# Adding the routed results inside the next layer's keys, and scoring both head units of the first layer side by side

## The chip, the cores and the metric

One core of a Trainium2 chip runs the whole program. The metric is the device time of one execution in microseconds (us); lower is better. Durations of single instructions come from one profiled execution.

## What is computed

Four layers, each with cross attention to a context of 77 positions and then a feed-forward part, both added to x through a gate tanh(g). x is 4 × 512 tokens by 128 features in float32; every attention normalises x first. Cut to what matters here:

```
x = x + tanh(g_xattn[0]) * L0_xattn(layernorm(x), ctx)       # 16 heads of 8
x = x + tanh(g_ffn[0])   * L0_ffn(layernorm(x))              # shared GEGLU + best of 8 experts
x = x + tanh(g_xattn[1]) * L1_xattn(ctx, layernorm(x), mask) # 16 heads of 8, relative bias
x = x + tanh(g_ffn[1])   * L1_ffn(layernorm(x))              # shared + best of 8 experts
x = x + tanh(g_xattn[2]) * L2_xattn(layernorm(x), ctx, mask) # 16 heads of 64
x = x + tanh(g_ffn[2])   * L2_ffn(layernorm(x))              # butterfly, dense
x = x + tanh(g_xattn[3]) * L3_xattn(layernorm(x), ctx)       # 8 heads of 16, rotary
x = x + tanh(g_ffn[3])   * L3_ffn(layernorm(x))              # best 2 of 16 experts

def L0_ffn(x):                       # L1_ffn is of the same form
    idx = argmax(x @ Wg)             # the expert of each token
    return geglu(x, shared) + geglu(x, expert[idx])
```

## The kernel before

x stays on the chip as 16 tiles of 128 tokens. The program names the layers l = 0 to 3; the text says first to fourth layer. It is written engine by engine (TensorE = PE, VectorE = DVE, ScalarE = ACT, GpSimd = POOL, and SP, which issues DMAs); the order on each engine is the order of the code, and engines meet at counting semaphores. A list of phases is run by all of them. Per layer these are `keys` (keys and values of the context), `attention`, and in the first and second layer `shared` part 0 (shared feed-forward for tokens of groups 0 to 2, a group being four tiles, together with the routing of tokens to experts), `routed` (24 tiles of tokens sorted by expert) and `shared` part 1 (group 3, while POOL gathers the experts' results back). Between most phases stands a barrier: each engine waits until all five have ended the phase.

`keys`: PE multiplies the context by the weights into PSUM, and the DVE and ACT write the arrays that attention reads. In the first two layers `keys` holds 16 blocks of 77 columns per batch, one for each head; a block is kT with all rows but the head's 8 set to zero (`heads8` selects them), so that a product over all 128 rows gives one head's scores. `key_blocks` and ACT's copies write them, the value blocks (DVE, L1439) hold the values with a head's mask. The third layer has its own `keys_phase2`: value products and key products (L665), the subtraction on the query weights (L1384), 16 groups of products of values with the output weights (L679, copied by DVE at L1388 and ACT in turns) and 16 heads of products of keys with query weights (L691, copied at L1391). PSUM limits how far PE runs ahead.

`shared` part 1 ends on the DVE with the last update of x (`new_x`, L1735) and then, for each group of four tiles, `add_routed` (L1748): wait for the four gathers of the group, x += gate × gathered rows, and the statistics of the four tiles (L1750). The next phase `keys` begins with `stats_phase` (L1369, mean and variance of all tiles), from which POOL makes 1/std (L1956 to L1960); the attention starts with it.

`attention` of the first layer: 16 heads in two units of 8 heads, 616 score columns each, as two halves of 308 in two PSUM banks. For each tile PE does, for each unit: scores (`score`, L730), transposing of the probabilities (L744), product with the values (`attend`, L770); and once a tile the transpose of the normalised x (L704), the queries (L710), the transpose of the output (L777), the output weights (`project`, L784) and, from the fifth tile on, the router's inputs (L742, L696) of a tile four before. The DVE takes the row maximum and subtracts it (`shift`), ACT takes the exponential (L1124) and copies transposed tiles (L1138, L1145), POOL sums 1/std. `second_norm` on ACT (L1210) writes the router's normalised input. The order on PE in a turn of the loop, in the code before:

```
transpose_probs(t, 0, p, start)
normalised(t + 2, k)
attend(t - 1, 1, 1, False)
queries(t + 2, k)
score(t + 1, 1, 1, 1 - k, False)
transpose_probs(t, 1, p + 1, False)
out_transpose(t - 1, 1 - k)
attend(t, 0, 0, start)
project(t - 1)
score(t + 2, 0, 0, k, False)
```

`score` for a unit waits until the unit before the last has been shifted. `routes` (DVE) and `routes_tail` (PE) in `shared` part 0 rank the tokens within their experts, while the shared products go on beside them.

## Time and profile before

| | |
|---|---|
| median of 3 runs | 937.58 us (935.57 to 938.06) |
| profiled execution, its own time | 937.71 us |
| its span in the trace | 935.9 us |
| PE busy | 749.0 us (80%) |
| PE weight loads busy | 622.0 us (66%) |
| DVE busy | 535.9 us (57%) |
| ACT busy | 447.5 us (48%) |
| POOL busy | 422.0 us (45%) |

The span runs from the first to the last instruction in the trace; the execution's own time also holds what lies around it. Busy shares are means over stages of different kinds.

### The profile page before, as it was taken

The page shows a single profiled execution, that of the slowest core. Times are in us where ns is not written, and L with a number is a line of the kernel's source. Part 1 is how long each engine was busy: PE and PEld are TensorE (multiplying, and loading weights), DVE is VectorE, ACT ScalarE, POOL GpSimd, SP SyncE. Part 2 cuts the span into 40 slices and gives each one's busy share as a digit, 9 for nine tenths or more (in the row PEclk, how much of TensorE's full clock was granted, in tenths as well). Part 3 has the DMA queues.
Part 4 walks back from the last instruction along what each step waited for, and adds up shares of the span by engine and source line. Part 5 has one row for each costly group of instructions (what it writes and reads, how often), then busy time and mean ns, then how long its engine had stood idle before and what let it go on. Part 6 is the DMA issues. An engine that isn't in the chain of part 4 may idle for free. (4 is left out here: it accounts for less than half of the span.)

```text
span 935.9 us, 16371 instructions
## 1 busy us (share of the span) xinstructions
PE 749.0 (80%) x4974; PEld 622.0 (66%) x4975; DVE 535.9 (57%) x1466; ACT 447.5 (48%) x1431; POOL 422.0 (45%) x603
## 2 busy tenths in 40 slices
PE   4899998799937999987997479999695899408940
PEld 3688874699726888845885367777464687308940
DVE  5576754266455999843443556777424476673524
ACT  4466652133325666661442159999432676104520
POOL 2567754399564555334003404555432022175255
PEclk9899999899978999999999699999798799657975
DMA  9951107234124000031111021000411000015642
GB/s 283 263 159 53 62 12 235 85 113 131 40 58 97 1 2 1 1 108 48 51 53 40 23 73 45 1 2 2 124 42 30 2 1 2 0 48 168 173 116 81
DMA packets 91959, 66.18 MB, mean 71 GB/s; under 512 B 21220, under 2 KB 82823, under 8 KB 91895
## 3 DMA queue, kind: packets, MB, share of 16 engines
q1 hardware_dynamic: 82500, 45.64, 17.8%
q0 software_dynamic: 6992, 18.63, 6.1%
q10 hardware_dynamic: 2402, 1.12, 0.4%
q8 instruction: 33, 0.54, 0.2%
q14 instruction: 32, 0.25, 0.1%
HBM read 46.02 MB, written 16.81 MB: 67 GB/s over the span
## 5 line engine op out<-in xcount | busy, mean ns | idle before, releaser
L1138 ACT ACTIVATE probsT<-psum 128x640 f32<-128x640 f32 x112 | 88.2, 788 | 62.3 <-PE psum L744 61.9
L730 PE MATMUL psum<-keys,qT 128*128 128x308 f32 x320 | 103.8, 452 | 2.6 <-DVE qT L1500 0.9
L1936 POOL DMA_INDIRECT xn_all<-sorted_out,pos x48 | 46.3, 964 | 112.4 <-DMA sorted_out<-y_out 78.4
L1782 DVE TENSOR_TENSOR hid<-hid,psum 128x256 f32<-128x256 f32 (+1 forms) x88 | 42.2, 502 | 87.5 <-ACT hid L1271 87.4
L2050 POOL DMA_INDIRECT sorted_in<-xn_all,pos x64 | 62.3, 973 | 59.4 <-DVE pos L1713 21.1
L1007 PE MATMUL psum<-xnT,region_r 128*128 128x128 f32 (+1 forms) x672 | 87.9, 285 | 0.1
L1007 PEld LDWEIGHTS psum<-xnT,region_r 128*128 128x128 f32 (+1 forms) x672 | 81.9, 196 | 2.3 <-DVE hid L1782 1.7
L1271 ACT ACTIVATE hid<-psum 128x256 f32<-128x256 f32 (+1 forms) x88 | 37.0, 448 | 81.7 <-PE psum L1007 81.7
L1132 ACT ACTIVATE probs<-psum,row_max 128x77 f32<-128x77 f32 x256 | 72.7, 469 | 3.1 <-DVE row_max L1472 3.1
L730 PEld LDWEIGHTS psum<-keys,qT 128*128 128x128 f32 x320 | 58.8, 204 | 18.5 <-issue 5.9
L1483 DVE TENSOR_REDUCE row_max<-psum 128x8 f32<-128x616 f32 x64 | 51.2, 799 | 25.0 <-PE psum L730 22.1
L770 PE MATMUL psum<-region_a,probsT 128*128 128x72 f32 (+1 forms) x480 | 62.0, 276 | 0.6 <-DVE x L1354 0.6
L770 PEld LDWEIGHTS psum<-region_a,probsT 128*128 128x128 f32 x480 | 57.9, 191 | 1.2 <-DVE x L1354 1.1
L1944 POOL TENSOR_SCALAR tile_var<-tile_mv 128x1 f32<-128x1 f32 x80 | 17.9, 224 | 77.4 <-DVE tile_mv L1350 77.0
L1943 POOL COPY mean_var<-tile_mv 128x1 f32<-128x1 f32 x48 | 9.1, 190 | 95.7 <-DVE tile_mv L1350 95.7
L744 PE MATMUL psum<-ident,probs 128*128 128x128 f32 x320 | 48.0, 282 | 3.3 <-POOL probs L2022 2.5
L744 PEld LDWEIGHTS psum<-ident,probs 128*128 128x128 f32 x320 | 38.2, 145 | 17.2 <-POOL probs L2022 9.7
L1946 POOL TENSOR_TENSOR rstd<-tile_var,minus_half 128x1 f32<-128x1 f32 x80 | 45.8, 573 | 6.7
L1998 POOL TENSOR_TENSOR region_a<-region_c,region_a 128x1232 f32<-128x1232 f32 x16 | 41.3, 2583 | 12.8 <-DVE psum L1480 7.2
L1758 DVE TENSOR_TENSOR keys<-keys,psum 128x512 f32<-128x512 f32 (+1 forms) x28 | 19.1, 684 | 47.0 <-ACT keys L1256 47.0
L1472 DVE TENSOR_REDUCE row_max<-psum 128x8 f32<-128x616 f32 x48 | 38.4, 799 | 12.3 <-PE psum L730 11.2
L1132 ACT ACTIVATE region_c<-psum,row_max 128x77 f32<-128x77 f32 x128 | 43.7, 602 | 0.0
(291 smaller groups left out, 1953.9 us busy)
## 6 DMA issues: line engine op xcount, KB each, us to landing
region_b<-in_L_ffn_up_weights POOLq DMA_DIRECT2D x9, 512.0 KB, 4.0
keys<-in_L_ffn_down_weights POOLq DMA_DIRECT2D x9, 512.0 KB, 4.2
region_a<-in_L_ffn_W SPq DMA_DIRECT2D x2, 2048.0 KB
sorted_in<-y_out SPq DMA_DIRECT2D x2, 2048.0 KB, 13.1
region_c<-sorted_in SPq DMA_DIRECT2D x16, 256.0 KB, 2.8
sorted_out<-region_c SPq DMA_DIRECT2D x16, 256.0 KB, 2.5
xin<-sorted_in SPq DMA_DIRECT2D x48, 64.0 KB, 1.8
sorted_out<-y_out SPq DMA_DIRECT2D x48, 64.0 KB, 1.6
```

What stands on the lines that cost most here:

```text
L730: last = mm(o, q[:, :], keys[:, at_k:at_k + UW // 2], start=True, stop=True)
L744: last = tr(psum[:, TRANSPOSED + i * P:TRANSPOSED + (i + 1) * P], P_SLOTS[l][k][:, c:c + P], ident[:, :])
L770: last = mm(bank(OUT, h * w, (h + 1) * w), pT, values[l][:, ds(b * (units * NC * w) + (h * NC + i) * w, w)], start=i == 0, stop=i == NC - 1)
L1007: last = mm(bank(2 * w + k, (i * C + c) * P, (i * C + c + 1) * P, parts=cn), up_now[k][:, (2 * i + w) * F + c0:(2 * i + w) * F + c0 + cn], ...
L1132: last = run(P_SLOTS[l][k][:, i * SK:(i + 1) * SK], bank(2 * (k % 2) + i // 4, (i % 4) * SK, (i % 4 + 1) * SK), ACT.Exp, bias=row_max[k][: ...
L1138: last = run(probsT[k][:, :], psum[:, TRANSPOSED:TRANSPOSED + TW], ACT.Copy)
L1483: nc.vector.reduce_max(row_max[p][:, :].rearrange("p (a h) -> p a h", a=2), src, AX.X).then_inc(s["row_max_done"], 1)
L1782: last = tt(hid[k][0:parts, a:b], hid[k][0:parts, a:b], bank(2 + k, a, b, parts=parts), ALU.mult)
L1936: pool.indirect_dma_start((keys if c else xn_all)[:, t * D:(t + 1) * D], None, sorted_out[l][c], bass.IndirectOffsetOnAxis(ap=pos[c][:, t: ...
L1946: tt(rstd[:, ds(t, 1)], tile_var[k][:, :], minus_half[:, 0:1], ALU.pow).then_inc(s["rstd_ready"], 1)
L1998: tt(bias1_masked[t % 2].rearrange("p (h k) -> p h k", k=SK), bias1[:, q * 2 * UW:(q + 1) * 2 * UW].rearrange("p (h k) -> p h k", k=SK), m ...
L2050: pool.indirect_dma_start(sorted_in[c], bass.IndirectOffsetOnAxis(ap=pos[c][:, t:t + 1], axis=0), xn_all[:, t * D:(t + 1) * D], None).then ...
```

## The change

1. **The joins.** No barrier stands any more between `shared` part 1 and the next `keys` (first to second layer, second to third). `add_routed` is now part of the DVE's `keys_phase` and stands between its pieces: in the second layer behind each batch's value blocks; in the third behind the value copies, ahead of groups 6 and 12, and ahead of head 4. The aggregate of the statistics follows the last add. Key products may start before the last update of x, up to what its PSUM banks allow (a wait for `x_new` stands then); the second layer's kT goes to another PSUM bank, its values to another place in `region_a`. ACT copies the repeated context of the second layer in four pieces behind the activations of `shared` part 1. POOL moves `down_T` ahead of the gathers. SP's four loads of the relative bias now wait only for the last shared products.
2. **First layer's attention.** `keys` holds 8 blocks per batch instead of 16: rows 0 to 63 of a block carry a head of unit 0, rows 64 to 127 one of unit 1 (`half_heads`, the sum of the two halves of `heads8`). `scores_of_both` makes both units' scores with four products over 64 rows, alternating between the row halves, and waits for both shifts of the tile before. PE, ACT and DVE have a new order for this layer.
3. **The tail of the routing.** In `routes_tail` the second shared product stands behind the last logits, ACT does its last second norm ahead of the first activation, and the DVE's two gatings are moved.

```diff
-            barriers.append(before if kind == "attention" and l in STREAMED else before + 1)
+            joined = (kind == "attention" and l in STREAMED) or (kind == "shared" and part_ == 1)
+            barriers.append(before if joined else before + 1)
...
-        values = {0: region_b, 1: region_a[:, 8192:12288], 3: region_a}
+        values = {0: region_b, 1: region_a[:, 9216:13312], 3: region_a}
...
+                    sp.wait_ge(s["up_psum"], z["up_psum"])
...
+                    if l == 1 and b == 1:
+                        pe.wait_ge(s["x_new"], before["x_new"])
...
+                pe.wait_ge(s["reloaded"], RELOADED_2)
                 for j in range(16):
+                    if j == 4:
+                        pe.wait_ge(s["x_new"], before["x_new"])
...
+                def scores_of_both(t):
+
+                    pe.wait_ge(s["qT_sbuf"], z["qT_sbuf"] + t + 1)
+                    if t:
+                        pe.wait_ge(s["scores_shifted"], z["scores_shifted"] + 2 * t)
+                    at_k = t // QT * UW
+                    for half in range(2):
+                        for h in range(2):
+                            rows_h = slice(64 * h, 64 * h + 64)
+                            last = mm(bank(2 * h + half, 0, UW // 2), qT[t % 2][rows_h, :],
+                                      keys[rows_h, at_k + half * (UW // 2):at_k + (half + 1) * (UW // 2)], start=True, stop=True)
+                            if half:
+                                last.then_inc(s["scores_psum"], 1)
 
...
+                        elif l == 0:
+                            transpose_probs(t, 0, 2 * k, start)
+                            if exists(t - 2, TILES):
+                                project(t - 2)
+                            if exists(t + 1, TILES):
+                                scores_of_both(t + 1)
+                            if exists(t + 2, TILES):
+                                if exists(t - 2, TILES):
+                                    new_x_read(t - 2)
+                                normalised(t + 2, k)
+                            if exists(t - 1, TILES):
+                                attend(t - 1, 1, 1, False)
+                            if exists(t + 2, TILES):
+                                queries(t + 2, k)
+                            transpose_probs(t, 1, 2 * k + 1, False)
+                            attend(t, 0, 0, start)
+                            if exists(t - 1, TILES):
+                                if exists(t + 2, TILES):
+                                    queries_read(t + 2)
+                                else:
+                                    new_x_read(t - 2)
+                                out_transpose(t - 1, 1 - k)
...
                 up(0, 0)
-                up(0, 1)
...
+                up(0, 1)
...
-                n, sel = (8, heads16) if l == 3 else (16, heads8)
+                n, sel = {0: (HG, half_heads), 1: (16, heads8), 3: (8, heads16)}[l]
...
+                        elif l == 0:
+                            probs_copy(t, 0, 0)
+                            if exists(t + 2, TILES):
+                                normalised(t + 2, k)
+                                queries(t + 2, k)
+                            if exists(t + 1, TILES):
+                                exps(t + 1, 0, 2 - 2 * k)
+                            probs_copy(t, 1, 1)
+                            if exists(t + 3, TILES):
+                                layer_norm(t + 3, 1 - k)
+                            if exists(t - 1, TILES):
+                                out_copy(t - 1)
+                            if exists(t - 3, TILES):
+                                second_norm(l, t - 3, z)
+                            if exists(t + 1, TILES):
+                                exps(t + 1, 1, 3 - 2 * k)
...
+                        if kind == "shared" and part == 1 and l == 0:
+                            last = run(repeated[:, c * UW:(c + 1) * UW].rearrange("p (h k) -> p h k", k=SK),
+                                       ctxT[:, c * SK:(c + 1) * SK].rearrange("p (h k) -> p h k", h=1).to_broadcast([P, HG, SK]), ACT.Copy)
+                            if c == B - 1:
+                                last.then_inc(s["repeated"], 1)
...
+            def add_routed(l, g, before):
+
+                dve.wait_ge(gathered[g], 64 * (l + 1))
+                if g == GROUPS - 1:
+                    dve.wait_ge(s["x_new"], before["x_new"])
+                cols_g = slice(g * 512, (g + 1) * 512)
+                link(nc.vector.scalar_tensor_tensor(x[:, cols_g], xn_all[:, cols_g], tanh_g[:, 4 + l:5 + l], x[:, cols_g], ALU.mult, ALU.add))
+                for t in range(4 * g, 4 * g + 4):
+                    last = nc.vector.bn_stats(stats[:, 6 * t:6 * t + 6], x[:, t * D:(t + 1) * D])
+                if g == GROUPS - 1:
+                    link(last)
+                    stats_phase(l + 1, 0)
...
+                    add_routed(1, 0, before)
...
+                        if j in (6, 12):
+                            add_routed(1, j // 6, before)
...
+                        if h == 4:
+                            add_routed(1, 3, before)
+                            nc.vector.memset(xn_all[:, :].rearrange("p (t e) -> p t e", e=D)[:, :, 0:1], 1.0)
...
+                    if l == 1:
+                        add_routed(0, b, before)
...
+                        elif l == 0:
+                            if exists(t - 2, TILES):
+                                new_x(t - 2, k)
+                            if exists(t + 1, TILES):
+                                shift(t + 1, 0, 2 - 2 * k, early and t == 0)
+                            if exists(t - 1, TILES):
+                                scale_out(t - 1, 1 - k)
+                            if exists(t + 1, TILES):
+                                shift(t + 1, 1, 3 - 2 * k, early and t == 0)
...
+                gate_hid(0)
...
-                gate_hid()
+                gate_hid(1)
...
-                if kind == "shared" and part == 1:
-                    for g in range(GROUPS):
-                        add_routed(g)
...
+                    if l == 0:
+                        nc.gpsimd.tensor_copy(down_T[:, :], down_result).then_inc(s["down_moved"], 1)
                     gather(l, 0, z["y_pairs"])
-                    if l == 0:
-                        nc.gpsimd.tensor_copy(down_T[:, :], down_result)
```

On PE, one turn of the loop of the first layer's attention (`normalised` L704, `queries` L710; ident is a transpose), before:

```order
L742 MATMUL psum<-ident,xn_all 128x128 [waits xn2_ready,probsT_sbuf,probs_ready]
L744 MATMUL psum<-ident,probs 128x128 x5
L704 MATMUL psum<-ident,xin 128x128 [waits xn_ready,x_new]
L770 MATMUL psum<-region_b,probsT 128x72 [waits probsT_sbuf]
...
L710 MATMUL psum<-xnT,wq 128x128 [waits xnT_sbuf]
L730 MATMUL psum<-keys,qT 128x308 [waits scores_shifted,qT_sbuf]
...
L744 MATMUL psum<-ident,probs 128x128 [waits probsT_sbuf,probs_ready]
...
L777 MATMUL psum<-ident,out_n 128x128 [waits out_scaled,qT_sbuf]
L696 MATMUL psum<-router_w,region_c 128x8 [waits router_in,out_scaled,probsT_sbuf]
L770 MATMUL psum<-region_b,probsT 128x72 x5
L784 MATMUL psum<-wo,outT 128x128 [waits outT_sbuf]
```

and with the change, from the transpose of the router's input on:

```order
L766 MATMUL psum<-ident,xn_all 128x128 [waits xn2_ready,probsT_sbuf,probs_ready]
L768 MATMUL psum<-ident,probs 128x128 x5
L808 MATMUL psum<-wo,outT 128x128 [waits outT_sbuf]
L752 MATMUL psum<-keys,qT 128x308 [waits scores_shifted,qT_sbuf]
...
L714 MATMUL psum<-ident,xin 128x128 [waits xn_ready,x_new]
L794 MATMUL psum<-region_b,probsT 128x72 [waits probsT_sbuf]
...
L720 MATMUL psum<-xnT,wq 128x128 [waits xnT_sbuf]
L768 MATMUL psum<-ident,probs 128x128 [waits probsT_sbuf,probs_ready]
...
L706 MATMUL psum<-router_w,region_c 128x8 [waits router_in,out_scaled,probsT_sbuf]
L794 MATMUL psum<-region_b,probsT 128x72 x5
L801 MATMUL psum<-ident,out_n 128x128 [waits out_scaled,qT_sbuf]
```

The scores of both units stand together right behind the projection (which now is one tile later), and the transpose of out_n closes the turn, directly ahead of the transpose that waits for xn2_ready.

On the DVE, from the last update of x to the heads of the third layer's keys, before:

```order
L1735 SCALAR_TENSOR_TENSOR x<-psum,tanh_g,x 128x512 [waits y_psum]
L1748 SCALAR_TENSOR_TENSOR x<-xn_all,tanh_g,x 128x512 [waits gathered0]
...
L1748 SCALAR_TENSOR_TENSOR x<-xn_all,tanh_g,x 128x512 [waits gathered1]
...
L1748 SCALAR_TENSOR_TENSOR x<-xn_all,tanh_g,x 128x512 [waits gathered2]
...
L1748 SCALAR_TENSOR_TENSOR x<-xn_all,tanh_g,x 128x512 [waits x_new,gathered3]
...
L1369 BN_AGGR mean_var<-stats 128x2 [waits phase_done]
...
L1380 TENSOR_SCALAR region_c<-psum,colk 128x308 [waits kv_psum] x8
L1384 TENSOR_TENSOR region_a<-region_a 128x8x127
...
L1388 COPY region_a<-psum 77x4x128 [waits kv_psum] x8
L1391 TENSOR_SCALAR keys<-psum 128x4x77 [waits kv_psum] x8
```

and with the change:

```order
L1842 SCALAR_TENSOR_TENSOR x<-psum,tanh_g,x 128x512 [waits y_psum]
...
L1465 TENSOR_SCALAR region_c<-psum,colk 128x308 [waits kv_psum] x8
L1451 SCALAR_TENSOR_TENSOR x<-xn_all,tanh_g,x 128x512 [waits gathered0]
...
L1470 TENSOR_TENSOR region_a<-region_a 128x8x127
...
L1476 COPY region_a<-psum 77x4x128 [waits kv_psum] x3
L1451 SCALAR_TENSOR_TENSOR x<-xn_all,tanh_g,x 128x512 [waits gathered1]
...
L1476 COPY region_a<-psum 77x4x128 [waits kv_psum] x3
L1451 SCALAR_TENSOR_TENSOR x<-xn_all,tanh_g,x 128x512 [waits gathered2]
...
L1476 COPY region_a<-psum 77x4x128 [waits kv_psum] x2
L1482 TENSOR_SCALAR keys<-psum 128x4x77 [waits kv_psum] x2
L1451 SCALAR_TENSOR_TENSOR x<-xn_all,tanh_g,x 128x512 [waits x_new,gathered3]
...
L1442 BN_AGGR mean_var<-stats 128x2 [waits dve_chain]
```

The four adds have moved from ahead of the phase into it, and the aggregate (L1369, now L1442) from its beginning to behind the second pair of heads; what waits for phase_done is gone between them.

## Rows read from the trace of the kernel before

**Rows 1.** Windows: from:to, length, busy us (count) of each engine, clock, DMA.
```profile
core 0: us, PE busy (x) PEld busy (x) DVE busy (x) ACT busy (x) POOL busy (x), PEclk, DMA share, GB/s
22.00:32.00 10.00, 7.44 (x15) 4.39 (x16) 2.04 (x4) 3.41 (x10) 6.50 (x11) 0.51 1.13 327
70.00:120.00 50.00, 50.00 (x359) 44.23 (x358) 34.75 (x93) 31.54 (x75) 38.00 (x67) 1.00 0.16 54
...
450.00:460.00 10.00, 9.50 (x79) 8.77 (x79) 4.56 (x12) 4.17 (x16) 0.00 (x0) 1.00 0.19 53
```

**Rows 2.** Page, costliest groups: busy, mean ns; idle before, what ended it.
```profile
L1936 POOL DMA_INDIRECT xn_all<-sorted_out,pos x48 | 46.3, 964 | 112.4 <-DMA sorted_out<-y_out 78.4
```

**Rows 3.** Timeline at the third layer's keys: start, duration, operation, [idle before <-what ended it].
```profile
511.48 0.75 DVE L1735 SCALAR_TENSOR_TENSOR x<-psum,tanh_g,x 128x512 f32<-128x512 f32 x1 [3.04 <-PE psum L935]
...
512.23 1.47 POOL L1936 DMA_INDIRECT xn_all<-sorted_out,pos  x1 [0.30 <-issue]
...
525.22 0.75 DVE L1748 SCALAR_TENSOR_TENSOR x<-xn_all,tanh_g,x 128x512 f32<-128x512 f32 x1 [3.32 <-DMA xn_all<-sorted_out,pos]
...
526.96 10.48 PE L665 MATMUL psum<-ctxT,region_a 128*128 128x308 f32 x32 [15.52 <-SPq L542]
...
533.78 1.21 DVE L1384 TENSOR_TENSOR region_a<-region_a 128x1016 f32<-128x1016 f32 x1
...
537.74 2.61 PE L679 MATMUL psum<-region_a,region_c 64*77 64x128 f32 x32
538.87 0.69 DVE L1388 COPY region_a<-psum 77x512 f32<-77x512 f32 x1 [3.67 <-PE psum L679]
...
548.83 4.38 PE L691 MATMUL psum<-region_c,region_a 64*128 64x308 f32 x31
...
549.29 4.11 DVE L1391 TENSOR_SCALAR keys<-psum 128x308 f32<-128x308 f32 x8
...
554.04 0.60 DVE L1333 TENSOR_SCALAR xin<-x,mean_var,rstd 128x127 f32<-128x127 f32 x2
```

**Rows 4.** Timeline at the second layer's keys.
```profile
264.66 0.75 DVE L1735 SCALAR_TENSOR_TENSOR x<-psum,tanh_g,x 128x512 f32<-128x512 f32 x1 [3.93 <-PE psum L935]
...
266.10 0.87 DVE L1750 BATCH_NORM_STATS2 stats<-x 128x6 f32<-128x128 f32 x4
...
275.25 0.75 DVE L1748 SCALAR_TENSOR_TENSOR x<-xn_all,tanh_g,x 128x512 f32<-128x512 f32 x1 [3.27 <-DMA xn_all<-sorted_out,pos]
...
276.96 7.96 SPq L538 DMA_DIRECT2D region_c<-rel_dram  x4
...
277.02 1.17 DVE L1369 BATCH_NORM_AGGREGATE mean_var<-stats 128x2 f32<-128x6 f32 x16
...
278.94 1.44 DVE L1425 TENSOR_TENSOR keys<-kT,heads 128x1232 f32<-128x1232 f32 x1
...
281.82 0.89 DVE L1439 TENSOR_TENSOR region_a<-psum,row_head 128x320 f32<-128x320 f32 x2 [1.45 <-PE psum L641]
282.06 0.29 POOL L1960 TENSOR_SCALAR minus_mean<-minus_mean 128x16 f32<-128x16 f32 x1
...
287.95 0.88 ACT L1150 ACTIVATE xin<-x,minus_mean,rstd 128x128 f32<-128x128 f32 x2
```

**Rows 5.** Timeline in the first layer: its keys, one tile of attention, its drain.
```profile
15.50 1.86 PE L641 MATMUL psum<-wv,region_r 128*128 128x128 f32 x7 [2.46 <-DVE region_b L1439]
...
88.88 1.20 PE L730 MATMUL psum<-keys,qT 128*128 128x308 f32 x4
...
89.08 0.35 DVE L1354 SCALAR_TENSOR_TENSOR x<-psum,tanh_g,x 128x128 f32<-128x128 f32 x1 [0.59 <-PE psum L784]
...
89.91 0.27 PE L742 MATMUL psum<-ident,xn_all 128*128 128x128 f32 x1
...
95.65 0.35 DVE L1354 SCALAR_TENSOR_TENSOR x<-psum,tanh_g,x 128x128 f32<-128x128 f32 x1 [0.59 <-PE psum L784]
...
134.22 0.30 PE L777 MATMUL psum<-ident,out_n 128*128 128x128 f32 x1 [0.77 <-DVE out_n L1514]
...
134.73 0.87 ACT L1210 ACTIVATE xn_all<-x,minus_mean,rstd 128x128 f32<-128x128 f32 x2
```

More of the change, by code:

```diff
@@ L874, in attention_phase @@
                 else:
+                    if l == 0:
+                        project(last - 1)
                     attend(last, 1, 1, False)
@@ L1740, in new_x @@
                             tile_stats(t, t % 2, z["stats_done"] + t)
-                def add_routed(g):
-                    dve.wait_ge(gathered[g], 64 * (l + 1))
-                    if g in groups:
-                        dve.wait_ge(s["x_new"], z["x_new"] + g - groups[0] + 1)
-                    cols_g = slice(g * 512, (g + 1) * 512)
-                    link(nc.vector.scalar_tensor_tensor(x[:, cols_g], xn_all[:, cols_g], tanh_g[:, 4 + l:5 + l], x[:, cols_g], ALU.mult, ALU.add))
-                    for t in range(4 * g, 4 * g + 4):
-                        nc.vector.bn_stats(stats[:, 6 * t:6 * t + 6], x[:, t * D:(t + 1) * D])
                 def gate_hid(g, c):
```

53 lines of the change are left out of this document (32 added, 21 removed).

## The prediction

> **What bounds the kernel now.** I read the windows of the first layer's attention (l=0) first: from 70 to 120 us TensorE (PE) is busy for 50.00 of 50 us at a granted clock of 1.00, the DVE for 34.75 [rows 1]. In that attention only less PE work, or an order that PE waits in, moves the time. The page's group of the gathers then shows what POOL does at the seams between layers: 48 indirect DMAs of 964 ns [rows 2], and POOL stands idle 112.4 us before them for results still to be stored. Third come the two seams in time order. Behind the second layer (l=1) the last DVE update of the shared FFN starts at 511.48, the last gather lands at 525.22, PE begins the keys of the third layer (l=2) only at 526.96, having waited 15.52 us for the barrier, and that layer's attention begins at 554.04 [rows 3]. Behind the first layer the same points are 264.66, 275.25, 277.02 and 287.95 [rows 4]. Between them PE and most of the DVE do nothing, and this is the idle time that the joins go for. Last, one tile of the first layer's attention, from one update of x to the next: 95.65 − 89.08 = 6.57 us [rows 5].
>
> **Join before the third layer's keys.** Nothing of the keys is removed; it starts 14 us sooner and the four adds move into it. I walk the DVE. An add with its statistics is 0.75 + 0.87 = 1.62 [rows 3, 4]. From the barrier (526.96) to the end of the weight subtraction (533.78 + 1.21) the DVE took 8.03, of which 1.17 was the aggregate that now comes later [rows 3, 4]: 6.86, plus the first add 1.62, from 511.48 + 0.75 = 512.23 on, gives 520.7. PE is no later: 12 of the 16 key and value products come after x_new, and 16 took 10.48, so 7.9, to 520.1, and an ACT copy of some 0.5. Then 16 groups of products as before, 548.83 − 537.74 = 11.1 [rows 3], to 531.8. The DVE copies 8 of them at 0.69 and makes two adds, 5.5 + 3.2 = 8.7, inside those 11.1. Heads: PE takes 4.38 for 31 records of 32, 0.28 a head, so head 4 at 532.9; there add 3 (1.62) and the aggregate (1.17), to 535.7; the six remaining DVE copies at 4.11 / 8 = 0.51 and what follows them (549.29 + 4.11 to 554.04 before, 0.64) to 539.4. POOL's chain for rstd, from the aggregate's end at 277.02 + 1.17 = 278.19 to 282.06 + 0.29, took 4.16 [rows 4]: 539.9, which ends last, and 540.0 with a hand-over of 0.1 (an estimate). 554.04 − 540.0 = **−14.0**. Gathers come in groups of four, each 0.964 + 0.30 of issue [rows 2, 3], 5.1 a group: they land at 515.2, 520.2 and 525.2 and are wanted from about 524.9, 529.0 and 532.9. So no gather is waited for, with at least 7.7 to spare. The bounds: −15 if the 0.6 between engines goes, −11 if PE's products run at the low clock after the gather wait (16 took 10.48 though 31 shorter ones took 4.38). The transfers of the rearranged weights (SP, 16 of 24 after the groups begin) move with the groups and keep their distance to the attention.
>
> **Join before the second layer's keys.** The work on the DVE from 265.41 (264.66 + 0.75): mask and kT copy 0.75 (from 278.19 to 278.94), key blocks 2 × 1.44, value blocks 4 × 0.89, adds 4 × 1.62, aggregate 1.17, together 14.8, to 280.3; with POOL's 4.16, 284.4, and a hand-over, 284.6 [rows 4]. Before, PE, ACT and DVE ended together only at 287.95. That is −3.3. The last gather landed at 275.25 and its add is now wanted at 265.41 + 0.75 + 2.88 + 3.56 + 4.86 = 277.5, 2.2 later; the copy of down_T (0.62) that now goes ahead of the gathers on POOL takes at most that from it, 1.6 left. ACT's copies (5.11 for 16 heads before; the repeated context in four pieces behind the gelus) lie in the gather time. PE stands without work for longer before that attention than it did (its value products now come earlier, between the adds), so I give back 1.0 for small products at the lower clock. An estimate: in 22 to 32, at 0.51 granted, PE has gaps at a similar start [rows 1]. **−2.3**, bounds −4 and +1. The four bias loads (SP issues them in 7.96 us [rows 4]) leave the keys and run beside the gathers; there they can cost what the gathers' 1.6 does not cover: a rival below. SP's later loads behind them (the next router) are wanted much later.
>
> **First layer's keys.** PE waited 2.46 for the DVE's value block, which stood behind a key block of 1.44 that is now 0.72 [rows 4, 5]; the POOL and ACT ends move less: **−0.5** (0 to −1.0).
>
> **First layer's attention.** Scores of both units now come from four products over 64 rows each, the two halves of the array side by side. Before: a unit's four records start at 88.88 and the next product at 89.91, 1.03, so 2.06 a tile. Products over 64 rows in alternating halves already exist in the third layer's heads: 31 records in 4.38, 0.141 each against 0.257 [rows 3, 5]. Eight records: 1.13. PE's work falls from 6.57 to 5.64 a tile. But the order now ends each turn with the transpose of out_n, and the first product of the next turn waits for a second norm that ACT makes behind the copy of that very transpose. In the drain, where nothing else lies between, the transpose starts at 134.22 and the first second norm ends at 134.73 + 0.44 = 135.17 [rows 5]. That is 0.95, with 0.1 for hand-overs on top (an estimate), less the transpose's own 0.11: a gap of 0.94. Period 5.64 + 0.94 = 6.58: the work saved comes back as a wait, **0 a tile** (−0.93 to +0.8, the latter if products did not overlap in part). The start: from 22 to 32 us the clock granted was 0.51 with PE busy for 7.44 [rows 1]; with more gaps it stays low for longer: **+1** (0 to +3).
>
> **Tail of the router** (second and third products of the shared FFN behind the last logits): DVE and ACT pieces change places in a stretch that ends with the same ranks: 0, within ±1 for both layers, two second norms of 0.44 each way [rows 5].
>
> **Sum.** −14.0 − 2.3 − 0.5 + 1.0 = −15.8, against the profiled execution's 937.71: 921.9. The median of the runs is 937.58, 0.13 below: **921.8**.
>
> What a page has to say on the two halves: the Trainium skill, TensorEngine Tiling (Array Packing), section PSUM Bottleneck, says that tiling speeds up TensorE but not the reading of PSUM, which may then become the bound. By it the DVE would bind: 34.75 / 50 × 6.57 = 4.57 a tile behind the scores' 1.13, 5.70 a tile; rows of this case say that PE's gap (6.58) binds before that.
>
> **Rivals.**
> *A. The gap does not form, or is filled.* The second norm is done in time because ACT runs ahead, and PE stays the bound: for it speaks the steady 50.00 of 50, against it the order itself. 5.64 to 5.70 a tile: 12 settled tiles × −0.9 = −11, so 911; half of it, 916. Chance 0.14.
> *B. The halves do not run side by side here*, since both wait for PSUM banks that the DVE reads: 8 records × 0.257 is the old 2.06, with the gap 7.5 a tile, 12 × 0.9 = +11, so 933. The heads of the third layer speak against it [rows 3]. Chance 0.07.
> *C. The gathers come late.* One issue beside a busy DVE took 1.47 instead of 0.94 [rows 3]. If the seven issues left after 265.4 all stretch by 0.53, the last lands 3.7 later, less 1.6 to spare: +2.1; with bias loads of 7.96 on the same DMA engines another 2 to 4. 924 to 928. Chance 0.12. A rule that agrees in direction: the Trainium skill, SBUF — State Buffer, section SBUF: two separate sides, has it that a DVE copy in its two-port mode keeps GpSimd from writing descriptors until it ends. The stretched row lies beside DVE operations with two inputs, not copies, so this trace does not show that rule.
> *D. Slower.* The gap of 0.94 in every turn makes the clock fall to its lower level in the first layer's attention. There PE's 5.64 take twice that, and the gap partly vanishes in it: about +4.7 a tile. It decides from the fourth tile (941); all 12 would give 978. Against it: from 450 to 460 PE is busy 9.50 of 10 and the clock is 1.00; for it: 0.51 at 7.44 of 10 [rows 1], and 5.64 of 6.58 is 8.6 of 10, between the two. Chance 0.06.
> *E. The joins do not join*: a wait kept inside (for the last update, or loads) leaves PE where it was: 936 or more. The order shows the waits gone. Chance 0.03.
>
> **How the numbers follow.** The forecast (917 to 926) has 0.58. About 0.3% of the time, 2.8 us, is what a measurement can tell from no change. Faster by more (below 934.8) is the forecast, A, B, C: 0.91; within: E and a mild D, 0.04; slower 0.05. The range 911 to 932 takes in A down to its PE-bound end, the bounds of the terms, and C; it leaves out most of B, D and E.
>
> **What would show it.** Right: third layer's attention starts 14 us closer to the last shared update, with no DVE wait for a gather in those keys; second layer's about 20 us behind its own (23.3 before); in the first layer's attention the score records cost 1.1 a tile, and PE waits 0.9 before the transposed second norm, "from ACT". Wrong: a period of 5.7 (A) or over 7 (B), DVE waits on "DMA xn_all" inside the second layer's keys (C), a granted clock below 1.00 from 40 to 130 (D).

## The result, and the profile after

The changed kernel takes 931.71 us (median of 20 runs, 926.32 to 937.32), the one before 937.44 (20 runs, 935.57 to 941.51): ratio 0.9936, with a 95% interval from 0.9916 to 0.9957. It is faster by 5.7 us, where 15.8 were forecast; the time lies at the upper edge of the stated range (911 to 932) and outside the forecast (917 to 926).

The profiled execution has a span of 930.0, 5.9 below before. I cut both traces at the points that end one stage and start the next. The first view is the timeline of the changed kernel at these points (start, duration, engine, line, operation; in brackets the idle time before it and what ended that).

```profile
21.08 0.45 PE L714 MATMUL psum<-ident,xin 128*128 128x128 f32 x1 [1.59 <-ACT xin L1203]
...
44.04 0.35 DVE L1427 SCALAR_TENSOR_TENSOR x<-psum,tanh_g,x 128x128 f32<-128x128 f32 x1 [0.92 <-PE psum L808]
...
127.48 0.35 DVE L1427 SCALAR_TENSOR_TENSOR x<-psum,tanh_g,x 128x128 f32<-128x128 f32 x1 [2.19 <-PE psum L808]
...
142.97 0.49 PE L808 MATMUL psum<-wo,outT 128*128 128x128 f32 x2 [0.37 <-ACT outT L1198]
...
272.69 0.75 DVE L1842 SCALAR_TENSOR_TENSOR x<-psum,tanh_g,x 128x512 f32<-128x512 f32 x1 [3.93 <-PE psum L985]
...
293.77 0.88 ACT L1203 ACTIVATE xin<-x,minus_mean,rstd 128x128 f32<-128x128 f32 x2 [12.58 <-POOLq L236]
...
517.37 0.75 DVE L1842 SCALAR_TENSOR_TENSOR x<-psum,tanh_g,x 128x512 f32<-128x512 f32 x1 [3.04 <-PE psum L985]
...
546.72 0.67 DVE L1406 TENSOR_SCALAR xin<-x,mean_var,rstd 128x127 f32<-128x127 f32 x2 [2.64 <-POOLq L236]
```

The same points of the kernel before, as far as [rows 3 to 5] do not have them:

```profile
22.91 0.45 PE L704 MATMUL psum<-ident,xin 128*128 128x128 f32 x1 [1.59 <-ACT xin L1150]
...
44.08 0.35 DVE L1354 SCALAR_TENSOR_TENSOR x<-psum,tanh_g,x 128x128 f32<-128x128 f32 x1 [0.37 <-PE psum L784]
...
121.94 0.35 DVE L1354 SCALAR_TENSOR_TENSOR x<-psum,tanh_g,x 128x128 f32<-128x128 f32 x1 [0.59 <-PE psum L784]
...
134.89 0.80 PE L784 MATMUL psum<-wo,outT 128*128 128x128 f32 x2 [0.37 <-ACT outT L1145]
```

| stage | before | after | difference |
|---|---|---|---|
| up to the first product of the first attention | 22.91 | 21.08 | −1.83 |
| that attention, to the first update of x | 21.17 | 22.96 | +1.79 |
| twelve tiles, first to thirteenth update | 77.86 | 83.44 | +5.58 |
| the rest of it, to the last projection | 12.95 | 15.49 | +2.54 |
| to the first layer's last shared update | 129.77 | 129.72 | 0 |
| first seam, to the second layer's attention | 23.29 | 21.08 | −2.21 |
| to the second layer's last shared update | 223.53 | 223.60 | 0 |
| second seam, to the third layer's attention | 42.56 | 29.35 | −13.21 |
| the rest of the span | 381.86 | 383.28 | +1.4 |

So in this pair of traces the seams (the stretches from the last shared update of one layer to the attention of the next) give 15.4, nearly what was forecast, and the first layer's attention takes 9.9 of it back. One turn of its loop in the changed kernel, in the timeline without weight loads and without POOL; settled turns follow each other at 7.08 (the update of x at 92.07, then 99.15 and 106.23), before at 6.57 [rows 5]:

```profile
90.96 0.30 PE L766 MATMUL psum<-ident,xn_all 128*128 128x128 f32 x1 [0.84 <-ACT xn_all L1279]
91.10 0.71 PE L768 MATMUL psum<-ident,region_c 128*128 128x128 f32 x5
91.64 0.39 PE L808 MATMUL psum<-wo,outT 128*128 128x128 f32 x2
...
91.96 1.31 PE L752 MATMUL psum<-keys,qT 64*128 64x308 f32 x8
...
93.20 0.33 PE L714 MATMUL psum<-ident,xin 128*128 128x128 f32 x1
93.30 0.80 DVE L1580 TENSOR_REDUCE row_max<-psum 128x8 f32<-128x616 f32 x1 [0.33 <-PE psum L752]
...
94.13 0.80 DVE L1582 TENSOR_TENSOR probs<-psum,row_max 128x616 f32<-128x616 f32 x1
...
94.71 0.71 PE L768 MATMUL psum<-ident,region_c 128*128 128x128 f32 x5
...
95.13 0.29 DVE L1611 TENSOR_TENSOR out_n<-psum,out_inv 128x128 f32<-128x128 f32 x1
...
95.57 0.36 PE L706 MATMUL psum<-router_w,region_c 128*128 128x8 f32 x2
...
96.93 0.27 PE L801 MATMUL psum<-ident,out_n 128*128 128x128 f32 x1
97.24 0.28 ACT L1198 ACTIVATE outT<-psum 128x128 f32<-128x128 f32 x1 [0.39 <-PE psum L801]
97.41 0.48 ACT L1279 ACTIVATE xn_all<-x,minus_mean,rstd 128x128 f32<-128x128 f32 x1
...
98.04 0.30 PE L766 MATMUL psum<-ident,xn_all 128*128 128x128 f32 x1 [0.84 <-ACT xn_all L1279]
```

Read it as a ring, that is, a chain of waits that comes back to its own start one turn later. The turn starts with the transpose that needs the second norm. From there it is 1.00 to the scores (91.96), 1.34 until the DVE may reduce them (93.30), 2.12 for the shift and the scaling of the output (to 95.42), 0.15 to PE's next product (L706, which waits for that scaling), 1.36 for it and the values (to 96.93), and 1.11 for PE's transpose, ACT's copy and ACT's second norm: 7.08. No engine is full: the window of settled turns (length, then the busy time of PE, of its weight loads, and of the DVE, ACT and POOL, then the clock) shows PE at 43.08 of 50 where it had 50.00 [rows 1].

```profile
70.00:120.00 50.00, 43.08 (x336) 35.79 (x334) 30.75 (x84) 30.68 (x71) 34.66 (x60) 1.00 0.16 54
```

### The profile page after: what moved, and what is told of

It is laid out like the page before. It is cut to its first block and busy times, and to the rows that moved or that the text cites. A ratio compares the mean times of both kernels' runs of the same rounds, so it can differ in the third digit from the quotient of the medians.

```text
span 930.0 us, 16344 instructions
## 1 busy us (share of the span) xinstructions
PE 742.5 (80%) x4974; PEld 609.1 (65%) x4975; DVE 529.1 (57%) x1467; ACT 447.4 (48%) x1426; POOL 424.1 (46%) x603
## 5 line engine op out<-in xcount | busy, mean ns | idle before, releaser
L2028 POOL DMA_INDIRECT xn_all<-sorted_out,pos x48 | 48.7, 1014 | 103.7 <-DMA sorted_out<-y_out 69.6
L740 PE MATMUL psum<-keys,qT 128*128 128x308 f32 x192 | 64.2, 463 | 1.9 <-DVE qT L1597 0.9
L1427 DVE SCALAR_TENSOR_TENSOR x<-psum,tanh_g,x 128x128 f32<-128x128 f32 x64 | 22.2, 347 | 47.1 <-PE psum L808 38.5
L740 PE MATMUL psum<-keys,xnT 128*128 128x308 f32 x128 | 42.5, 459 | 2.8 <-ACT probs L1185 2.5
```

The source lines that it names most:

```text
L740: last = mm(o, q[:, :], keys[:, at_k:at_k + UW // 2], start=True, stop=True)
L2028: pool.indirect_dma_start((keys if c else xn_all)[:, t * D:(t + 1) * D], None, sorted_out[l][c], bass.IndirectOffsetOnAxis(ap=pos[c][:, t: ...
```

## The experiments

The theory after this reading (theory 1): the joins are right, and the loss is that ring. Its rivals: the joins cost something elsewhere (theory 2 in the expectations of the first two kernels), or the products over 64 rows are the disappointment. Every kernel is compared with the kernel before, run on the same chip. The kernels ran on different chips, so where two changed kernels are set against each other, it is by the difference of their ratios, times 937.4.

### The joins and the attention, each by itself

`joins_only` has the first layer's attention as before (the branches with the new order, on PE, ACT and DVE, are never taken):

```diff
-                        elif l == 0:
+                        elif l == 99:
...
-                n, sel = {0: (HG, half_heads), 1: (16, heads8), 3: (8, heads16)}[l]
+                n, sel = {0: (16, heads8), 1: (16, heads8), 3: (8, heads16)}[l]
```

> The changed kernel with the first layer's attention, its keys and its order as before; the joins and the tail of the routing stay. Theory 1 (the joins do what was worked out, and the loss is in the new order of the first layer's attention): the two seams save 2.2 and 13.2 as in the changed kernel's trace, 1.4 of it comes back behind the third layer's keys, so about 14 less than before: 923, ratio 0.985; first layer's attention at 6.57 a tile again. Theory 2 (the joins themselves disturb something later, so that about 10 of their gain is lost outside of the attention): 930 or more, ratio 0.992.

Measured: 926.1, ratio 0.9876 (0.9853 to 0.9899), so 11.6 less than before, with 9.5 to 13.8 inside the interval. In its trace the seams take 21.08 and 29.36, the same as in the changed kernel, and the settled period is 6.57 again:

```profile
77.62 0.35 DVE L1427 SCALAR_TENSOR_TENSOR x<-psum,tanh_g,x 128x128 f32<-128x128 f32 x1 [0.59 <-PE psum L808]
84.19 0.35 DVE L1427 SCALAR_TENSOR_TENSOR x<-psum,tanh_g,x 128x128 f32<-128x128 f32 x1 [0.59 <-PE psum L808]
```

The 15.4 of the seams are not all in the time: even the upper end of the interval is below them. Two things stand against each other here. Stages in which nothing was changed differ between single executions: this one has its first product at 24.76 instead of 22.91, and 131.94 between the last projection and the last shared update, where `attention_only` has 127.43. And the seams with their barriers are not fixed either. In the trace of `attention_only`, which has both barriers, they take 22.63 and 39.87, not 23.29 and 42.56: its last group of gathers begins and ends earlier against the last shared update (the first gather of the second seam is issued 9.7 ahead of it, at 507.23, where the kernel before has 8.05, at 503.43). Against that trace the joins give 12.1, and not 15.4, which is near the 11.6. The joined seams themselves are steady: 21.05 to 21.26 and 29.35 or 29.36 in the traces of all nine kernels that have both joins.

`attention_only` is the kernel before with the new keys, scores and order of the first layer:

```diff
+                        elif l == 0:
+                            transpose_probs(t, 0, 2 * k, start)
...
+                            out_transpose(t - 1, 1 - k)
```

> The kernel before with only the first layer's new keys, score products and order; no joins, no new tail. Theory 1: the first layer's attention takes 9.9 longer and its keys 1.8 less, as in the changed kernel's trace: +8, 945.5, ratio 1.009, a period of 7.08 a tile. Theory 2: the period was long because of something that the joins or the tail bring; alone it is 6.6 or less, ratio 1.00.

Measured: 945.18, ratio 1.0099 (1.0069 to 1.0128), 7.8 more than before by the medians and 9.3 by the ratio; settled period 7.08. That part of the change, alone, makes the kernel slower. Theory 2 has fallen for both: the period of 7.08 is there without the joins, and gone without the new order.

### Taking the second norm out of the ring

`norm_first` changes the place of one call on ACT:

```diff
+                            if exists(t - 3, TILES):
+                                second_norm(l, t - 3, z)
                             if exists(t - 1, TILES):
                                 out_copy(t - 1)
-                            if exists(t - 3, TILES):
-                                second_norm(l, t - 3, z)
```

> The changed kernel, with ACT's second norm of a turn put ahead of the copy of the transposed output instead of behind it. Theory 1 (a closed loop: scores 1.34, shift 1.6, scaling of the output 0.6, wait and values 1.5, transpose and second norm 1.1, transposes and projection 1.0, together 7.08): the second norm no longer waits for PE's last transpose, the 1.0 goes and the period is 6.1, so 12 settled turns save 12: 920, ratio 0.981. Rival (DVE or ACT is the bound behind that gap, or PE's own work is): the period stays at 6.8 to 7.1 and the gap shows up at another wait, ratio 0.99 or more. The slower clock at the end of that attention (133 to 136) should be gone too if the gaps cause it.

Measured: 925.95, ratio 0.9878 (0.9855 to 0.9901), 5.4 less than the changed kernel by the ratios; period 6.42, not 6.1. So 0.66 of the 1.0 is gone. The trace shows the other third at the same wait, for another reason: ACT comes to the norm only after a copy (100.78, 0.69) and a layer norm (101.36, 0.49).

```profile
101.36 0.49 ACT L1203 ACTIVATE xin<-x,minus_mean,rstd 128x128 f32<-128x128 f32 x1
101.75 0.48 ACT L1279 ACTIVATE xn_all<-x,minus_mean,rstd 128x128 f32<-128x128 f32 x1
101.93 0.28 PE L801 MATMUL psum<-ident,out_n 128*128 128x128 f32 x1
102.24 0.28 ACT L1198 ACTIVATE outT<-psum 128x128 f32<-128x128 f32 x1
102.37 0.30 PE L766 MATMUL psum<-ident,xn_all 128*128 128x128 f32 x1 [0.17 <-ACT xn_all L1279]
```

The expectation on the clock came out as far as it goes: from 132 to 136 it is 1.00. But it is 0.55 from 136 to 138, behind the last projection, and the kernel before, without any such gap, has 0.50 in the same place. The fall has moved and not gone.

`norm_earlier` puts it ahead of those two:

```diff
                                 exps(t + 1, 0, 2 - 2 * k)
+                            if exists(t - 3, TILES):
+                                second_norm(l, t - 3, z)
                             probs_copy(t, 1, 1)
                             if exists(t + 3, TILES):
                                 layer_norm(t + 3, 1 - k)
-                            if exists(t - 3, TILES):
-                                second_norm(l, t - 3, z)
```

> As norm_first, with ACT's second norm another two operations earlier, ahead of the second copy of transposed probabilities and the layer norm. In norm_first the settled period was 6.42, with PE waiting 0.33 for that norm still. Theory 1 (closed loop through PE's order): those 0.33 go, period 6.08 and 4 less than norm_first: 922, ratio 0.983. Rival (ACT is the bound there and the wait moves to the copy of the probabilities): 6.4 again, ratio 0.988.

Measured: 919.32, ratio 0.9806 (0.9779 to 0.9833): 18 less than before, 12 less than the change. This version beats both kernels. The transpose of out_n and the one behind it on PE now start 0.11 apart:

```profile
98.48 0.27 PE L801 MATMUL psum<-ident,out_n 128*128 128x128 f32 x1
98.59 0.27 PE L766 MATMUL psum<-ident,xn_all 128*128 128x128 f32 x1
...
99.56 1.31 PE L752 MATMUL psum<-keys,qT 64*128 64x308 f32 x8
...
100.90 0.80 DVE L1580 TENSOR_REDUCE row_max<-psum 128x8 f32<-128x616 f32 x1 [0.33 <-PE psum L752]
...
103.17 0.36 PE L706 MATMUL psum<-router_w,region_c 128*128 128x8 f32 x2
...
104.53 0.27 PE L801 MATMUL psum<-ident,out_n 128*128 128x128 f32 x1
```

The period is 6.05 (98.48 to 104.53), the ring without its last piece: 1.08 + 1.34 + 2.27 + 1.36. From 7.08 to 6.42 to 6.05 with nothing but the place of one ACT instruction: the place of the second norm was worth 1.03 a turn, and the ring is the cause. (The interval reaches from 0.9779 to 0.9833, the changed kernel's begins at 0.9916.)

`norm_scores_first` tried to shorten the ring further, with the scores ahead of the transposes and the projection on PE:

```diff
+                            if exists(t + 1, TILES):
+                                scores_of_both(t + 1)
                             transpose_probs(t, 0, 2 * k, start)
                             if exists(t - 2, TILES):
                                 project(t - 2)
-                            if exists(t + 1, TILES):
-                                scores_of_both(t + 1)
```

> As norm_first, and on PE the scores of both units come first in a turn, ahead of the transposes and the projection. Theory 1: the loop is then 1.34 + 1.6 + 0.6 + 1.5 + 0.1 = 5.2, shorter than PE's own work of 5.8, so PE becomes the bound again: period 5.8, 12 turns save 15 against the changed kernel: 916, ratio 0.977. Rival: the product groups side by side or ACT's order set 6.1 or more, no better than norm_first.

Measured: 935.51, ratio 0.9981 (0.9965 to 0.9996), period 7.01: a miss, and worse than norm_first. It is also 4.2 slower than the changed kernel, though its turns are no longer. In its trace that lies at the start: 28.86 from the first product to the first update of x, where the changed kernel has 22.96, with a granted clock of 0.50 from 32 to 44 (0.90 there). The ring went round another way. The DVE's turn begins with the update of x, which waits for the projection; that is now behind the scores, and the reduction, whose scores were ready, stands in the queue behind the update:

```profile
98.31 0.39 PE L808 MATMUL psum<-wo,outT 128*128 128x128 f32 x2
...
98.73 0.35 DVE L1427 SCALAR_TENSOR_TENSOR x<-psum,tanh_g,x 128x128 f32<-128x128 f32 x1 [2.55 <-PE psum L808]
...
99.14 0.33 PE L714 MATMUL psum<-ident,xin 128*128 128x128 f32 x1 [0.45 <-DVE x L1427]
...
99.55 0.78 DVE L1580 TENSOR_REDUCE row_max<-psum 128x8 f32<-128x616 f32 x1
```

The DVE sat idle for 2.55 ahead of the update, though PE had done the scores and gone on at 97.59. I had followed PE's order and not asked what stands first on the DVE.

### What the products over 64 rows are worth

`norm_full_rows` is norm_earlier with products over 128 rows and 16 key blocks:

```diff
-                            rows_h = slice(64 * h, 64 * h + 64)
-                            last = mm(bank(2 * h + half, 0, UW // 2), qT[t % 2][rows_h, :],
-                                      keys[rows_h, at_k + half * (UW // 2):at_k + (half + 1) * (UW // 2)], start=True, stop=True)
+                            k0 = 2 * at_k + h * UW + half * (UW // 2)
+                            last = mm(bank(2 * h + half, 0, UW // 2), qT[t % 2][:, :], keys[:, k0:k0 + UW // 2], start=True, stop=True)
```

> As norm_earlier, but the scores of both units from four products over all 128 rows with 16 key blocks a batch, as before the change. If products over 64 rows run side by side (8 records in 1.24 instead of 2.06), this costs 0.8 a tile on PE: period 6.9 instead of 6.1, 11 more. If they do not, it costs nothing: the period stays.

Measured: 930.1, ratio 0.9909 (0.9880 to 0.9939), 9.7 more than norm_earlier; period 6.68 against 6.05, so 0.63 where PE's own saving is 0.84 (the records to the next product take 2.08, from 102.15 to 104.23, against 1.24). The rest is the wait for the scaling of the output, which falls from 0.3 to 0.1. PE is the bound again, busy for 50.00 of 50 in the window from 70 to 120. The DVE starts on the first unit's scores after 1.76 (102.15 to 103.91), 0.42 later than with 64 rows, and its scaling (105.61) then waits for PE's values:

```profile
102.15 2.24 PE L752 MATMUL psum<-keys,qT 128*128 128x308 f32 x8
...
103.91 0.80 DVE L1579 TENSOR_REDUCE row_max<-psum 128x8 f32<-128x616 f32 x1 [0.65 <-PE psum L752]
...
104.34 1.23 PE L793 MATMUL psum<-region_b,probsT 128*128 128x72 f32 x10
...
105.61 0.26 DVE L1606 RECIPROCAL out_inv<-psum 128x16 f32<-128x16 f32 x1
```

Of the 9.7, twelve turns make 7.5 in the traces; the start took 25.92 instead of 22.97.

`unit_by_unit` changes the order of the four products, `same_rows` their place. The latter leaves out unit 1's own scores, so its result is not that of the program, and only its time is used:

```diff
-                    for half in range(2):
-                        for h in range(2):
+                    for h in range(2):
+                        for half in range(2):
```

> The changed kernel with the four score products in the order unit 0, unit 0, unit 1, unit 1, so that neighbours use the same 64 rows. If side by side needs alternating rows, the eight records take 2.0 instead of 1.24 and the period grows from 7.08 to about 7.7, +8. If each record is simply cheaper with 64 rows, they stay at 1.2 and the first unit comes 0.3 earlier to the DVE: period 6.9 to 7.0, -1 to -2.

Measured: 932.19, ratio 0.9936 (0.9909 to 0.9964), the changed kernel's own ratio; period 7.08, eight records in 1.24 in either order.

```diff
-                            rows_h = slice(64 * h, 64 * h + 64)
+                            rows_h = slice(0, 64)
```

> The changed kernel with all four score products of a tile on rows 0 to 63; unit 1 so gets unit 0's scores, the rest is computed as ever. The order of the products made no difference in unit_by_unit (8 records in 1.24 either way). If a record over 64 rows is cheaper by itself, they take 1.24 here too and the period stays 7.08. If it takes two halves of the array working at the same time (the queue of records pairing them up whatever their order), they take 2.0 here, and the period grows by 0.6 to 0.8 to 7.7 or more, +8 in all.

Measured: 952.06, ratio 1.0125 (1.0091 to 1.0159), 18 more than the changed kernel where 8 were expected; period 7.91. In its trace twelve turns make 10.0 of that, and 8.9 lie at the start (31.90 where the changed kernel has 22.96), with a clock of 0.50 from 32 to 44. The timeline of same_rows, and then that of unit_by_unit:

```profile
90.84 2.34 PE L752 MATMUL psum<-keys,qT 64*128 64x308 f32 x8
...
93.11 0.33 PE L714 MATMUL psum<-ident,xin 128*128 128x128 f32 x1
```

```profile
92.67 1.31 PE L752 MATMUL psum<-keys,qT 64*128 64x308 f32 x8
93.91 0.33 PE L714 MATMUL psum<-ident,xin 128*128 128x128 f32 x1
```

2.27 (93.11 − 90.84) with all on the same rows, 1.24 (93.91 − 92.67) with two halves. A product over 64 rows is thus no cheaper here than one over 128 (8 records at 0.257 are 2.06); it is the two halves working at the same time that saves, and neighbours in the program need not alternate. The Trainium skill, page TensorE: Matmul & The Clock Gate, Part 3: Packing small matmuls, says of such a product that most of the array sits idle, and that the fix is to run several at the same time in one array. These two traces agree, with 2.27 and 1.24.

### The seams

`barrier_2nd_seam` and `barrier_1st_seam` put one barrier back each; the adds stay in the keys. The first of them (the other has l == 1):

```diff
-            joined = (kind == "attention" and l in STREAMED) or (kind == "shared" and part_ == 1)
+            joined = (kind == "attention" and l in STREAMED) or (kind == "shared" and part_ == 1 and l == 0)
```

> The changed kernel with the barrier ahead of the third layer's keys put back (the adds stay inside the keys). The walk of the prediction: the seam begins only when POOL has issued its last gather, some 14.7 after the last shared update, and then takes 29 as now: seam 44 instead of 29.35, the time 14 more than the changed kernel. If the join gained mainly by moving the adds under other work, the seam would be some 35 to 38, 6 to 9 more.

Measured: 945.61, ratio 1.0070 (1.0043 to 1.0096), 12.6 more than the changed kernel by the ratios. PE starts the keys at 532.85, 12.5 behind the last shared update (520.37), and the attention follows at 563.07: seam 42.70 instead of 29.35.

```profile
532.85 10.34 PE L675 MATMUL psum<-ctxT,region_a 128*128 128x308 f32 x32 [12.52 <-SPq L547]
...
563.07 0.67 DVE L1406 TENSOR_SCALAR xin<-x,mean_var,rstd 128x127 f32<-128x127 f32 x2 [1.42 <-POOLq L236]
```

> The changed kernel with the barrier ahead of the second layer's keys put back (the adds stay inside the keys). The barrier opens when POOL has issued its last gather, about 10 to 12 behind the last shared update, and the keys with four adds take 15 on the DVE and 4.2 on POOL behind it: seam 30 to 31 instead of 21.1, +9 to +10. If it is the gathers and not the DVE's work that the seam waits for in the changed kernel, the barrier costs less, +4 to +6.

Measured: 945.9, ratio 1.0060 (1.0030 to 1.0090), 11.6 more than the changed kernel; seam 31.51 (278.52 to 310.03) instead of 21.08, so 10.4. In both it is the early start that pays: with the barrier back each seam is as long as in the trace of before, or longer (42.70 and 42.56, 31.51 and 23.29), since the adds then stand behind the barrier too.

### The tail of the routing

`tail_undone` has the second shared product ahead of the logits again, with ACT's and the DVE's pieces at their old places:

```diff
                 up(0, 0)
+                up(0, 1)
...
-                up(0, 1)
                 up(0, 2)
```

> The changed kernel with the tail of the routing as before. From the last projection of the first layer's attention to the router's copy the trace of before has 7.45, that of the change 5.96. Theory 1 (the ranks' chain is on the path up to the scatter): undone costs 1.5 per layer, +3. Rival (what was forecast: the stretch ends with something else): no difference, within 1.

Measured: 931.42, ratio 0.9911 (0.9883 to 0.9938), against 0.9936 (0.9916 to 0.9957) of the changed kernel. The intervals overlap, and what difference there is goes the other way: the gain of 3 in theory 1 is excluded, and whether the new tail costs something within 1, as forecast, or up to some 5, is not shown. The ranks do begin earlier with the new tail (router's copy 5.96 behind the last projection in the changed kernel, at 148.93, and 7.46 in tail_undone, at 151.46), and no gain comes of it.

## Why the prediction was wrong

**The third layer's keys: right.** Forecast −14.0, measured −13.2 against the trace of before (−10.5 against that of attention_only). The walk holds closely: the aggregate was to end 24.2 behind the last shared update (535.7 − 511.48) and ended 23.9 behind it (540.08 + 1.17 − 517.37). What was missed is the hand-over to the attention, which starts 1.41 behind the end of POOL's chain (545.31), where 0.1 was allowed. No add waited for a gather.

**The second layer's keys: right on the sum, half right inside.** −2.3 forecast, −2.2 measured. The walk to the end of the aggregate holds, 15.6 behind the last shared update in both. But that the sum agrees so well is luck: the 1.0 given back was for small products at the lower clock, and what took its place is again the hand-over, 1.42 from the end of POOL's chain (292.35) to the attention (293.77), where 0.2 was allowed. It is there at both joined seams, and 0.12 where a barrier is put back (309.91 to 310.03 in barrier_1st_seam, 562.95 to 563.07 in barrier_2nd_seam). What it consists of is open. And the spare 1.6 of the gathers was used up: the last add stands with 0.67 of waiting, and the gathers' issues had stretched as in rival C (beside the DVE's key blocks, first and third line):

```profile
274.09 1.44 DVE L1520 TENSOR_TENSOR keys<-kT,heads 128x1232 f32<-128x1232 f32 x1
...
274.79 1.56 POOL L2028 DMA_INDIRECT xn_all<-sorted_out,pos  x1 [0.30 <-issue]
...
280.16 1.42 DVE L1520 TENSOR_TENSOR keys<-kT,heads 128x1232 f32<-128x1232 f32 x1
...
280.62 1.79 POOL L2028 DMA_INDIRECT xn_all<-sorted_out,pos  x1 [0.30 <-issue]
...
285.41 0.75 DVE L1451 SCALAR_TENSOR_TENSOR x<-xn_all,tanh_g,x 128x512 f32<-128x512 f32 x1 [0.67 <-DMA xn_all<-sorted_out,pos]
```

So rival C was there, at 0.7 instead of 2 to 6. The four bias loads, now issued from 267.50 on, did no harm that shows: the issues without a key block beside them take 0.95.

**The first layer's attention: the step that failed.** The prediction put it at 6.58 a tile, "0 a tile" of change, within −0.93 and +0.8; it is 7.08, +0.51. Term by term: PE's work 5.64 forecast, 5.76 measured (the eight score records 1.24 instead of 1.13); the gap for the second norm 0.94 forecast, 1.00 measured. These two were nearly right and make 0.2 of the miss of 0.5. The other 0.3 is a term that was not in the sum: PE also waits 0.3 ahead of L706 and the values (94.71, with five products at 0.11 each, to 95.57), for the scaling of the output of the tile before, which on the DVE stands behind the first shift. The prediction looked at the DVE only as a load, 4.57 a tile behind 1.13 of scores, 5.70 in all, and found PE's 6.58 to be more. But an engine that is never full can still be a piece of the ring: the DVE can begin only when the scores are there, these come behind the gap of the second norm, and so a late turn of PE makes the DVE late and PE wait once more. The right sum was that of the ring, 1.00 + 1.34 + 2.12 + 0.15 + 1.36 + 1.11; I summed one engine's work and one wait. From the first update of x to the thirteenth this cost 5.6 (twelve turns at 0.51 would be 6.1; the first ones differ).

**The start and the drain.** +1.8 until the first update of x where +1 was allowed, with a granted clock of 0.90 from 32 to 44 (0.98 before); and +2.5 in the drain, where nothing was. In the drain the granted clock fell in this execution (window from 134 to 136):

```profile
134.00:136.00 2.00, 2.00 (x12) 2.00 (x10) 0.52 (x3) 0.87 (x2) 1.84 (x3) 0.50 0.00 0
```

In unit_by_unit it is 1.00 in the same window, with PE busy for 1.84, and from the thirteenth update to the last projection pass 13.9 instead of 15.5. So some 1.6 of the drain is the lower level of the clock (0.50, which is 1.2 GHz). Both barrier kernels show the same as the changed one, attention_only and tail_undone the same as unit_by_unit, all with turns of 7.08: not each execution with those gaps has it. The other 0.9 is the ring once more, in the turn behind the thirteenth update (7.08 in unit_by_unit, 6.06 before). Rival D (the clock) thus came true at the end only: from 44 to 132 the clock is 1.00, with PE at 43.08 of 50 from 70 to 120. Whether the clock also makes the changed kernel's times spread more (11.0 between lowest and highest, 5.9 in 20 runs before) was not tried. The start is a candidate: with the order of the changed kernel it takes 22.96 here, 24.08 in attention_only (0.74 from 32 to 44) and 25.66 in tail_undone (0.59).

**The rest.** The first layer's keys gave 1.8 in this pair of traces; between executions that point moves by more than that (20.7 to 24.8 over all kernels), so the forecast −0.5 is neither shown nor refuted. The tail: no gain, as forecast; that it is within 1 is not shown. The 1.4 at the end of the span does not come back in norm_earlier (381.2 from 536.10 to its end at 917.3, before 381.86), so it is no cost of the change.

Rival A (the gap does not form, 911 or 916) did not come true in the changed kernel. norm_earlier takes the gap away, and its period is still 6.05, not 5.64 to 5.70, for the DVE's 0.3 is left in it. Rival B had the right place, a period over 7, and with 933 a price near the truth, by luck: the halves do run side by side.

## What to carry to other kernels

When an order written by hand is changed, sum the ring: start at one instruction of the engine that bounds, follow each wait through the other engines to the same instruction one turn later, and compare that with the busiest engine's work; the period is the larger one, and an engine with spare time can stand in the ring. Look, for each engine, at what stands first in its turn: an operation put there that waits for something late holds back all behind it (the second norm behind the copy on ACT, the update of x ahead of the reduction on the DVE), and moving that one operation gave 12 us here, twice the whole change. Where a barrier is taken away, follow the late data through the queue it now joins, and give the transfers that run beside it more room than they had alone.

## What the hardware showed that was not expected

Products over 64 rows on different halves of the array run at the same time even when each stands next to one on its own half: 8 records in 1.24 in both orders, 2.27 when all use the same half.

An indirect DMA's issue on POOL takes 0.95, but 1.56 and 1.79 when it runs beside a DVE product of two arrays in SBUF of 1.44 (and 1.15 beside shorter ones); the same within 0.01 in the traces of joins_only, norm_earlier and unit_by_unit. In barrier_1st_seam, where the DVE does nothing beside the last seven gathers, they take 0.95 or 0.96 each. The Trainium skill, page SBUF — State Buffer, section Who interferes with whom, says that such a DVE operation contends with what GpSimd reads, but infers that writing descriptors is spared; these traces do not bear that inference out for an indirect DMA: its issue is held up by about as much as the two overlap (0.61 at 0.74 of overlap, 0.84 at 0.96). That it is this contention, and not something else about the key block, is argued and not shown.
